# Graph layers beside a dense residual product: two banks for the dense normalisation, the first layer's edge work ordered ahead of the dense sub-steps, look-ups six groups ahead, the last bias added by VectorE

### What does this kernel compute?

```python
def block0(x):                       # h = x @ W_emb + b_emb, then two relational layers
    for l in range(2):
        W   = einsum('rb,bdf->rdf', w_coe[l], bases[l])
        T   = einsum('nd,rdf->rnf', h, W)
        agg = segment_sum(T[etype, src] * norm, dst, N)
        h   = relu(batchnorm(agg + h @ self_loop[l]))
    return h
def block1(x):                       # one relational layer (mean per type), then attention
    h = sum_r mean_{edges of type r into dst}(x[src]) @ W[r] + x @ root + bias1
    return gat(h, src, dst, gat_w, att_src, att_dst, gat_bias)   # 4 heads, softmax over dst
x = layernorm(x + block0(x))
x = layernorm(x + block1(x))
return x
```

### What does the change do?

- The centering product of odd dense sub-steps goes to bank 3, that of even ones to bank 7, up to those between layers 0 and 1. The edge rows of layer 0 go to bank 0, which the transposes use too, so these two now wait for each other.
- In layer 0 each engine does its edge work (rows, way back, node sums, mask, and the stores' issue) ahead of the dense sub-steps of the same step.
- VectorE makes the projection `pT` before the reciprocal of the second deviation, in every dense sub-step.
- GpSimd's look-ups of slots in layer 1 run 6 groups ahead of the gathers, not 12, with a semaphore for each of the 6.
- In layer 2 TensorE leaves out the bias product; VectorE copies the rows out of PSUM and adds the bias, in place of ScalarE's copy.
- The small statistics of the dense stream lie in one tile.

```diff
@@ -105,8 +105,9 @@
         hT, p2, z2 = ([sb(f"{n}{k}", [P, SW]) for k in range(2)] for n in ("hT", "p2_", "z2_"))
-        m2, var1, sd1, rs1, zv, sd2, rs2 = ([sb(f"{n}_{k}", [P, SUB]) for k in range(2)]
-                                            for n in ("m2", "var1", "sd1", "rs1", "zv", "sd2", "rs2"))
+        small = sb("small", [P, 14 * SUB])
+        m2, var1, sd1, rs1, zv, sd2, rs2 = ([small[:, (2 * i + k) * SUB:(2 * i + k + 1) * SUB] for k in range(2)]
+                                            for i in range(7))
         ident = sb("ident", [P, P])
@@ -114,6 +115,7 @@
         A8 = sb("A8", [P, 2 * H])
+        B2R = sb("B2R", [P, D])
         C8 = sb("C8", [P, 2 * H])
@@ -196,6 +198,9 @@
 
+        EARLY = 6
+
+
 
@@ -209,7 +214,7 @@
         pool_tick, dve_order = sem("pool_tick"), sem("dve_order")
-        slots_set, slots_found = sem("slots_set"), sem("slots_found")
+        slots_set, slots_found = sem("slots_set"), [sem(f"slots_found{k}") for k in range(EARLY)]
         gathered = [sem(f"gathered{k}") for k in range(8)]
@@ -274,6 +279,13 @@
             return 0 if l < 2 else min(max(s - 1, 0), NG[2]) if l == 2 else NG[2]
+
+
+        TURNS = {k - 2 for kind, l, i, steps in ITEMS for k in steps if l == 0 or (kind, l) == ("between", 1)}
+        OTHER_BANK = [q for q in sorted(TURNS) if q >= 0 and q % 2]
+
+        def norm_bank(q):
+            return BK[3] if q in OTHER_BANK else BK[7]
 
@@ -489,9 +501,11 @@
                     before(l, s)
+                if kind == "step" and l == 0:
+                    after(l, s)
                 for k in steps:
                     dense(k)
-                if kind == "step":
+                if kind == "step" and l:
                     after(l, s)
@@ -562,27 +576,23 @@
 
-            def look_up(t):
-                g_.indirect_dma_start(
-                    out=slot_i[:, t:t + 1], out_offset=None, in_=sm_d,
-                    in_offset=bass.IndirectOffsetOnAxis(ap=src_i[:, t:t + 1], axis=0),
-                    bounds_check=node_bound, oob_is_err=False).then_inc(slots_found, 16)
-
-            EARLY = 12
-            for t in range(GRP[1][EARLY][0]):
-                look_up(t)
-            g_.wait_ge(slots_found, GRP[1][EARLY][0] * 16)
+            def look_up(g):
+                for t in range(GRP[1][g][0], sum(GRP[1][g])):
+                    g_.indirect_dma_start(
+                        out=slot_i[:, t:t + 1], out_offset=None, in_=sm_d,
+                        in_offset=bass.IndirectOffsetOnAxis(ap=src_i[:, t:t + 1], axis=0),
+                        bounds_check=node_bound, oob_is_err=False).then_inc(slots_found[g % EARLY], 16)
+
+            for g in range(EARLY):
+                look_up(g)
 
             g_.wait_ge(rows_taken, FIRST[1])
             g_.wait_ge(table_stored, NG[0] * 16)
             for g in range(NG[1]):
-                if g >= EARLY:
-                    g_.wait_ge(slots_found, sum(GRP[1][g]) * 16)
+                g_.wait_ge(slots_found[g % EARLY], sum(GRP[1][j][1] for j in range(g % EARLY, g + 1, EARLY)) * 16)
                 gather("h", g, h_d, slot_i, g3, slot_bound)
                 if EARLY + g < NG[1]:
-                    t0, w = GRP[1][EARLY + g]
-                    for t in range(t0, t0 + w):
-                        look_up(t)
+                    look_up(EARLY + g)
             g_.wait_ge(rows_normal, NG[1] + 1)
@@ -653,15 +663,16 @@
                     pe.wait_ge(p_ready, q + 1)
-                    if q >= 1:
-                        pe.wait_ge(z_ready, q)
+                    bank = norm_bank(q)
+                    if (same := [j for j in range(q) if norm_bank(j) is bank]):
+                        pe.wait_ge(z_ready, same[-1] + 1)
                     for t in range(n):
-                        nc.tensor.matmul(BK[7][:, t * (D + 1):(t + 1) * (D + 1)], pT[q % 3][:, t * D:(t + 1) * D], KC[:, :],
+                        nc.tensor.matmul(bank[:, t * (D + 1):(t + 1) * (D + 1)], pT[q % 3][:, t * D:(t + 1) * D], KC[:, :],
                                          start=True, stop=True)
                     pe.wait_ge(p_squared, q + 1)
                     for t in range(n):
                         o = SUB * (D + 1) + t
-                        last = nc.tensor.matmul(BK[7][:, o:o + 1], p2[q % 2][:, t * D:(t + 1) * D], KC[:, D:D + 1],
+                        last = nc.tensor.matmul(bank[:, o:o + 1], p2[q % 2][:, t * D:(t + 1) * D], KC[:, D:D + 1],
                                                 start=True, stop=True)
@@ -691,6 +702,10 @@
                 pe.wait_ge(srcT_ready, n)
+                if l == 0 and g >= 2:
+                    pe.wait_ge(rows_taken, g - 1)
+                if l == 1 and g == 0:
+                    pe.wait_ge(rows_taken, FIRST[1])
                 for t in range(w):
@@ -738,12 +753,16 @@
                 b = B3[:, (OFF_B0, OFF_B1, OFF_B2)[l]:][:, 0:D]
-                pe.wait_ge(srcT_ready, n + 1)
+                pe.wait_ge(srcT_ready, min(n + 2, NG[0]) if l == 0 else n + 1)
                 pe.wait_ge(rows_taken, n)
-                nc.tensor.matmul(BK[3][:, 0:c], ones3[:, :], bc_mid(b, w), start=True, stop=False)
+                if l == 1 and g == 0:
+                    pe.wait_ge(z_ready, OTHER_BANK[-1] + 1)
+                bank = BK[3] if l else BK[0]
+                if l != 2:
+                    nc.tensor.matmul(bank[:, 0:c], ones3[:, :], bc_mid(b, w), start=True, stop=False)
                 for t in range(w):
-                    last = nc.tensor.matmul(BK[3][:, t * D:(t + 1) * D], XT[n % 2][:, t * P:(t + 1) * P], M[l][:, :],
-                                            start=False, stop=(t == w - 1))
+                    last = nc.tensor.matmul(bank[:, t * D:(t + 1) * D], XT[n % 2][:, t * P:(t + 1) * P], M[l][:, :],
+                                            start=(l == 2), stop=(l == 2 or t == w - 1))
                 last.then_inc(rows_made, 1)
@@ -768,12 +787,13 @@
                     pe.wait_ge(back_taken, s - 1)
+                    pe.wait_ge(rows_taken, s)
                     for r in range(R):
                         last = nc.tensor.transpose(BK[r // 4][:, r % 4 * D:(r % 4 + 1) * D], Wr[:, r * D:(r + 1) * D], ident[:, :])
                     last.then_inc(weight_products, 1)
                     pe.wait_ge(act_weights, 4)
                     pe.wait_ge(sums_ready, s)
-                    pe.wait_ge(rows_taken, s)
+                    pe.wait_ge(z_ready, max(q for q in OTHER_BANK if q <= max(k for _, l_, s_, ks in ITEMS for k in ks if (l_, s_) < (0, s)) - 2) + 1)
                     for r in range(R):
@@ -784,6 +804,10 @@
                         messages(l, s)
+                    if l == 0 and 0 <= s < NG[0]:
+                        rows(l, s)
+                    if l == 0 and 0 <= s - 1 < NG[0]:
+                        back(l, s - 1)
                 for k in steps:
@@ -800,9 +824,9 @@
                 if kind == "step":
-                    if l != 1 and 0 <= s - 1 < NG[l]:
+                    if l == 2 and 0 <= s - 1 < NG[l]:
                         back(l, s - 1)
-                    if 0 <= s < NG[l]:
+                    if l and 0 <= s < NG[l]:
                         rows(l, s)
@@ -865,7 +889,7 @@
                     q, y, n = a
-                    mean = BK[7][:, 0:n * (D + 1)].rearrange("p (t f) -> p t f", f=D + 1)[:, :, D]
+                    mean = norm_bank(q)[:, 0:n * (D + 1)].rearrange("p (t f) -> p t f", f=D + 1)[:, :, D]
                     act.wait_ge(q_made, q + 1)
@@ -944,8 +968,7 @@
                     act.wait_ge(x_kept[g % 4], (g // 4 + 1) * 16)
-                nc.scalar.activation(g3[:, t0:t0 + w, :], cut(BK[3][:, 0:c], D), ACT.Copy if l == 2 else ACT.Relu
-                                     ).then_inc(rows_taken, 1)
+                nc.scalar.activation(g3[:, t0:t0 + w, :], cut(BK[0][:, 0:c], D), ACT.Relu).then_inc(rows_taken, 1)
 
@@ -997,16 +1020,20 @@
                         deviation(s - 1)
+                    if l == 0 and 0 <= s < NG[0]:
+                        take_rows(l, s)
+                    if l == 0 and 0 <= s - 1 < NG[0]:
+                        take_back(l, s - 1)
+                    if l == 0 and 0 <= s < NG[0]:
+                        nodes(l, s)
                 for i, k in enumerate(steps or [None]):
                     if k is not None:
                         dense(k)
-                    if i == 0 and kind == "step" and 0 <= s < NG[l]:
+                    if i == 0 and kind == "step" and l and 0 <= s < NG[l]:
                         nodes(l, s)
                 if kind == "step":
-                    if l != 1 and 0 <= s - 1 < NG[l]:
+                    if l == 2 and 0 <= s - 1 < NG[l]:
                         take_back(l, s - 1)
-                    if l != 1 and 0 <= s < NG[l]:
-                        take_rows(l, s)
                     if l == 1 and 0 <= s - 1 <= NG[1]:
@@ -1157,6 +1184,7 @@
```

(45 more changed lines are left out.)

### What does the profiler show before the change?

How to read it: one execution, slowest core, us unless ns; L and a number is a source line. 1 busy time by engine, 2 the same in 40 slices (tenths; PEclk the granted TensorE clock), 3 DMA queues, 4 the chain that set the end, 5 groups by cost and what they waited for, 6 DMA issues and landing times.

```text
span 1479.2 us, 20374 instructions
## 1 busy us (share of the span) xinstructions
PE 1204.9 (81%) x5839; PEld 791.4 (54%) x5839; DVE 975.4 (66%) x2597; ACT 737.8 (50%) x2002; POOL 870.6 (59%) x805
## 2 busy tenths in 40 slices
PE   0559879889888899899989979999999788529860
PEld 0145555555555666555555646556555665428750
DVE  5756535554555568888888866665665578869860
ACT  0125656665444696777777852222222468703330
POOL 5777777778788778777600047770000577605775
PEclk9969989999999999999999979999999889859995
DMA  5555756566776546666666332221211223202321
GB/s 133 124 179 167 154 109 159 139 193 207 226 230 194 165 123 200 198 203 207 217 208 210 117 93 57 68 59 50 62 50 35 73 86 113 91 14 83 101 70 34
DMA packets 192394, 192.47 MB, mean 130 GB/s; under 512 B 30652, under 2 KB 153445, under 8 KB 192044
## 3 DMA queue, kind: packets, MB, share of 16 engines
q1 hardware_dynamic: 163588, 167.00, 38.2%
q0 software_dynamic: 25184, 21.18, 5.8%
q10 hardware_dynamic: 3512, 2.99, 0.9%
HBM read 142.59 MB, written 66.19 MB: 141 GB/s over the span
## 4 chain that ended last, share of the span: by engine, by line
PE 40%; ACT 19%; DVE 15%; issue 12%; POOL 7%; DMA 5%; ACTq 1%; SPq 1%; DVEq 0%; POOLq 0%
PE BK L727 11%; POOL out L601 7%; PE BK L735 6%; DVE EW L1271 4%; PE BK L719 3%; ACT hT L892 3%; PE BK L745 2%; PE BK L659 2%; DVE CBM L1233 2%; ACT p L880 2%; ACT XD L981 2%; ACT G L981 2%; ACT Z L904 2%; PE BK L664 2%; ACT xT L886 2%
## 5 line engine op out<-in xcount | busy, mean ns | idle before, releaser
L541 POOL DMA_INDIRECT G<-l_d,slot_i x98 | 99.1, 1011 | 185.3 <-issue 185.3
L541 POOL DMA_INDIRECT G<-y_d,slot_i x98 | 108.3, 1105 | 160.0 <-issue 160.0
L735 PE MATMUL BK<-CBM,V 128*128 128x512 f32 (+1 forms) x400 | 179.4, 591 | 0.0
L659 PEld LDWEIGHTS BK<-KC,pT 128*128 128x128 f32 x782 | 105.9, 198 | 130.5 <-issue 130.0
L727 PE MATMUL BK<-CBM,V 128*128 128x512 f32 (+1 forms) x400 | 173.2, 586 | 0.0
L659 PE MATMUL BK<-KC,pT 128*128 128x129 f32 x782 | 119.2, 290 | 64.7 <-DVE Z L1210 64.7
L1233 DVE TENSOR_TENSOR CBM<-CBM,EW 128x2048 f32<-128x2048 f32 (+1 forms) x50 | 112.5, 2249 | 78.7 <-ACT EW L928 67.7
L601 POOL DMA_INDIRECT out<-CBM,lead_i x98 | 97.9, 999 | 83.5 <-ACT CBM L1029 54.3
L1271 DVE TENSOR_TENSOR_SCAN EW<-FLG,EW,BK 128x512 f32<-128x512 uint8 x96 | 120.1, 1251 | 28.7 <-PE BK L727 27.8
L1252 DVE SCALAR_TENSOR_TENSOR CBM<-TYP,EW 128x512 f32<-128x512 uint8 (+1 forms) x200 | 122.7, 676 | 19.7 <-PE BK L727 18.9
L541 POOL DMA_INDIRECT XD<-in_x,lead_i x98 | 115.0, 1174 | 29.9 <-issue 29.9
(11 more groups left out here) (311 smaller groups left out, 2590.5 us busy)
## 6 DMA issues: line engine op xcount, KB each, us to landing
CBM<-cb_d SPq DMA_DIRECT2D x48, 1024.0 KB, 7.4
XB<-in_x SPq DMA_DIRECT2D x130, 192.0 KB
out<-Z SPq DMA_DIRECT2D x130, 192.0 KB, 1.9
xs_d<-G SPq DMA_DIRECT2D x24, 256.0 KB, 8.1
hT_d<-EW SPq DMA_DIRECT2D x24, 256.0 KB, 2.3
h_d<-EW SPq DMA_DIRECT2D x24, 256.0 KB, 3.2
EW<-hT_d SPq DMA_DIRECT2D x24, 256.0 KB, 3.3
EW<-xs_d SPq DMA_DIRECT2D x24, 256.0 KB, 7.1
```

What stands on the lines that cost most here:

```text
L541: g_.indirect_dma_start(out=to[:, t, :], out_offset=None, in_=table, in_offset=bass.IndirectOffsetOnAxis(ap=idx[:, t:t + 1], axis=0), boun ...
L659: nc.tensor.matmul(BK[7][:, t * (D + 1):(t + 1) * (D + 1)], pT[q % 3][:, t * D:(t + 1) * D], KC[:, :], start=True, stop=True)
L735: last = nc.tensor.matmul(u, V[l][:, b * D:(b + 1) * D], cb[:, b, :], start=False, stop=(b == B - 1))
```

### What were the times without the change?

| | |
|---|---|
| time, median of 3 | 1478.9 us (1473.51 to 1481.09) |
| the profiled execution's own time | 1480.97 us |
| its span | 1479.2 us |
| TensorE busy | 1204.9 us, 81% |
| VectorE busy | 975.4 us, 66% |
| ScalarE busy | 737.8 us, 50% |
| GpSimd busy | 870.6 us, 59% |
| chain that ended last | TensorE 40%, ScalarE 19%, VectorE 15%, issue 12%, GpSimd 7%, DMA 5% |
| layer 0 / dense between / layer 1 / layer 2 (from the trace) | 96 to 508 / to 556 / to 862 / 878 to 1150 us |

### What happened to the run time?

The edit saved 2.8% of the run time.

The changed kernel takes 1437.1 us (1435.7 to 1438.9) against 1478.8 us; the ratio is 0.9724, 95% interval 0.9695 to 0.9752. The profiled execution has a span of 1435.8 us.

A forecast was written before the change was run, and what follows sets the result against it. TensorE sets the pace in layer 0, with gaps opened by hand-overs; removing them was to save 32 us there, plus 4 in layer 1 and 6 in layer 2: 42 us, so 1437 us, range 1418 to 1459.

The forecast's parts named there:

- 32 us for layer 0: First layer: long and short steps together were to save about 32 us of the forecast's 42 us.
- 30 less 8 in the long steps: Layer 0: twelve long steps save 30 us, about 8 us of it lost ahead of the relation products.
- 16 in the short ones: Layer 0: thirteen short steps, from 12.2 us to 10.9 us each, give 16 us if GpSimd's gathers keep up.
- both hand-overs cost time, the full bank and the scan behind a dense sub-step: Layer 0: products waiting for VectorE to empty one bank and the scan behind a dense sub-step open TensorE's gaps.
- TensorE's own work as the floor, 16.3 and 10.5 us a step,: Layer 0: 7.5 us of edge work plus 2.9 us per sub-step at full clock, so 16.3 and 10.5 us.
- ScalarE would hold the long steps at 17.8 us: Layer 0: ScalarE's 13 to 15 us of work in a long step leaves some waits, so 17.8 us was taken.
- 8 us would be lost ahead of the relation products, to a load of x,: Layer 0: about 8 us lost where transfers already end the waits; the chain has 13.6 us for one load of x.
- GpSimd's gathers keep up in the short steps at 10.4 us a group: Layer 0 short steps: gathers have to keep up; an issue every 1.3 us makes 10.4 us for a group.
- six groups of look-ups only keep the gathers off the path: Layer 1 look-ups: six groups instead of twelve end 31 us earlier, which only keeps the gathers off the path.
- The earlier projection in layer 1, forecast at 4 us,: Second layer: projection ahead of the reciprocal starts the scan some 0.3 us earlier in half the steps, 4 us.
- The bias product, forecast at 6 us,: Third layer, where TensorE never rests: dropping the bias product saves 0.24 us, 25 times, 6 us.
- the rows in bank 0 could hold TensorE and make the kernel slower: Rows in the transposes' bank hold TensorE 1 us longer in each of 25 steps: 1504 us; slower given 0.03.

### Why was the prediction right in the sum and wrong in several of its terms?

The forecast was 1437 us in 1418 to 1459, and the kernel takes 1437.1. The direction and the main mechanism were right; so close a hit is luck. The forecast was a sum of 32 us for layer 0, 4 for layer 1 and 6 for layer 2. In the profiled executions layer 0 ended 31.6 us sooner, layer 1 gained 10.9 us and layer 2 4.2 us, while 3.3 us went lost between the layers and in the rest. And the 32 us are themselves a cancellation: the forecast's own terms for the layer, 30 less 8 in the long steps and 16 in the short ones, add up to 38, and no price was given for the 6 us that it held back, beside a remark that GpSimd has to keep up. Measured from its first messages to its last, the layer lost 38.6 us, 22.5 in the long steps and 16.1 in the short ones; 7.0 us of it were gone because the first messages came later.

**The main cause** of the 42 us is the order of layer 0. In the kernel before, the copy out of a transposes' bank, the scan and the node sums stood behind dense sub-steps on ScalarE and VectorE. TensorE waited 19.6 us for that copy and 23.1 us for the centering bank, and behind a wait of 1.64 us in a long step its granted clock fell to 0.76. Putting only the order into the old kernel shortened layer 0 from 399.9 to 367.5 us and the kernel to 0.9872 of its time (0.9846 to 0.9898), 19.8 us. That it is not more goes with the look-ups, twelve groups ahead, which then held the gathers of layer 1 until 514 us; TensorE waited 9.2 us for them. The profiled spans make a ladder: 1479.2 us before, 1460.8 with the order alone, 1446.2 with the look-ups six groups ahead, the bank changes and the bias added by VectorE as well, and 1435.8 with the projection ahead of the reciprocal on top. The second rung was not taken apart.

**That both hand-overs cost time, the full bank and the scan behind a dense sub-step** was the first step. The order's part holds. The bank's part was a misjudgement: with one bank again the kernel takes 1440.8 us, ratio 0.9721 (0.9683 to 0.9758) against 0.9724. The bank shortens a long step from 17.4 to 16.3 us, yet the short steps start at 335.9 us with it and at 337.9 us without, behind a wait for gathers. Only with GpSimd's scatters left out does it pay: 330.7 against 342.0 us for the layer, one execution each. The Trainium skill's "PSUM — Partial Sum Buffer" says in "Summary: rules for kernel authors" to let a matmul go to a different bank while another is read. The waits of 0.33 us for VectorE ahead of two of the three centering products in a long step of the one-bank kernel agree; what it is worth depends on what else bounds the layer.

**TensorE's own work as the floor, 16.3 and 10.5 us a step,** was right as a floor: the steps that no transfer holds take 16.3 and 10.4 us, with TensorE busy throughout. **That ScalarE would hold the long steps at 17.8 us** was wrong: it was taken to have 13 to 15 us of work in such a step, has 12.6 us in the kernel before and 12.3 in the changed one, and the steps reach the floor. Half of the step's gain of 4.0 us was not waiting but clock: TensorE was busy 18.33 us at 0.92 and is busy 16.30 us at 1.00.

**That 8 us would be lost ahead of the relation products, to a load of x,** was near: that step was to gain 2.5 us like the others and went from 33.8 to 37.0 us, so 5.7 us were lost, with a wait of 7.3 us for a load of x.

**That GpSimd's gathers keep up in the short steps at 10.4 us a group** was wrong twice. A group takes 11.7 us of GpSimd, and in the kernel before it was 11.9: at 10.4 us a step TensorE runs into the gathers, and the short steps from 377 us on take 10.6 to 12.3 us. And they bite earlier than that. Before the gathers of group 12 come 98 scatters, so the first of them is issued at 303.3 us, and in the changed kernel the last two long steps take 27.4 and 18.4 us instead of 16.3 each, which no term of the forecast had. The long steps at the floor, 1.5 us shorter each than forecast, roughly paid for these 13.2 us. GpSimd's timeline at the end of its gathers for layer 0 is nearly the same in both kernels, before:

```profile
449.12 1.00 POOL L541 DMA_INDIRECT XD<-in_x,lead_i  x1 [0.31 <-issue]
450.43 2.41 POOL L566 DMA_INDIRECT slot_i<-sm_d,src_i  x1 [0.30 <-issue]
```

and after:

```profile
449.84 1.00 POOL L555 DMA_INDIRECT XD<-in_x,lead_i  x1 [0.30 <-issue]
451.14 1.00 POOL L581 DMA_INDIRECT slot_i<-sm_d,src_i  x1 [0.30 <-issue]
```

An engine with slack before (TensorE reached the last group some 35 us after it was issued) became the limit. All four kernels with the new order and all scatters start their last messages of layer 0 between 464.0 and 466.1 us, whatever else they do; with the scatters left out it is 430.2. The late first messages of the changed kernel (7.0 us later than before, with a wait of 5.2 us for a load of bias parts) are not of the change: in the profiles of its five variants they start at 97.8 to 99.5 us. They cost little, as the one-bank kernel, which starts 5.5 us sooner, comes to its short steps 2.0 us later.

**That six groups of look-ups only keep the gathers off the path** was right, and understated: with twelve and the new order, layer 1 took 7.9 us more than in the kernel before and the stretch ahead of it 6.2 us more. With six, and the reciprocal still first, these two take 12.4 us less than with twelve. That comparison changes the banks and the bias too, so the size is not shown for the look-ups alone; the wait of 9.2 us for the gathers is, and it is gone.

**The earlier projection in layer 1, forecast at 4 us,** was worth more: the layer went from 277.5 to 266.6 us, and with the reciprocal first again it took 279.1 us and the kernel 1447.0 us. The mechanism is right, the size was not: the scan starts 0.5 us sooner after the Z rows, not 0.3, and it helps in two steps of every three, those with one dense sub-step, which shorten by 0.4 to 1.0 us, and not in half of them.

**The bias product, forecast at 6 us,** gave less. Layer 2 is 4.2 us shorter, but 21 steps of 11.13 instead of 11.24 us make only 2.3 of it. Most of the rest lies in the first step, 10.2 instead of 11.8 us, and that step takes 10.0 to 11.6 us among the kernels without the product. TensorE's work did fall by 0.41 us a step, more than the 0.24 that was counted. But 0.30 of it returned as a wait: the way back's copy on ScalarE stands behind the scan and the node sums, and TensorE had never been early enough to meet it. With the copy ahead of the node sums the step takes 10.83 us. The bias sum on VectorE does not hold the step there: TensorE is busy without a gap.

**That the rows in bank 0 could hold TensorE and make the kernel slower** is a real danger that the order averts: with the edge work behind the dense sub-steps and the rows in bank 0 the kernel took 1495.1 us, 0.9% more than before, and TensorE waited 47.2 us for ScalarE to empty that bank.

What stays open: twelve groups of look-ups in the changed kernel itself were not tried, nor bank 3 for its rows, nor why the stretch behind layer 2 takes 2.8 us more.

### What carries over to other kernels?

When one list of steps interleaves two streams, put the short work that another engine waits for (the copy that frees a bank, the scan that carries into the next group) ahead of the long independent work on every engine; in this kernel that took 32 us out of one layer, 20 us out of the whole, and needed no extra buffer. Before counting the gain of a faster stretch, note when the engine that feeds it issues its last item: here GpSimd's last gather at 449 us put a floor under the end of the layer, and what a second bank and a start 5 us earlier brought vanished into it. Take the feeding engine's pace from the trace over many items (11.7 us for a group) and not from its shortest record times the count (10.4 us). And where a fully busy engine loses work, look for the wait that stands just behind its work: of the 0.41 us of a removed product 0.30 came back as a wait for a copy that had stood just behind it.

### What did the runs show that I had not expected?

- A wait of 1.64 us of TensorE was followed by a stretch at clock 0.76, and the products of that long step took 2.0 us longer, so that wait cost about twice its length. Waits of 1.60 us in each of the short steps left the clock at 0.99.
- GpSimd issues an indirect transfer of 128 rows every 1.3 us at best (1.00 us busy, 0.30 us of issue), whether it is a gather, a scatter or a look-up of 4 bytes a row. In the short steps of the changed kernel an issue that starts during VectorE's multiplication by the coefficients (2.29 us) lasts 2.1 to 3.1 us, and a group of eight takes 11.7 us on the mean.
- Leaving out 97 such scatters of 4 bytes a row also shortened the step with the relation products from 37.0 to 28.8 us. TensorE's wait of 7.3 us for a load of x, which SyncE issues, is gone from that step; what in the scatters delayed the load was not separated.
